# A state-space and mixture-of-experts layer on eight cores: weight casts moved to GpSimd, the first chunk fed from its casts' buffers, the second expert product and the step-size delta placed later

**Profiler page.** How to read it: one execution, slowest core, us unless ns; L and a number is a source line. 1 busy time by engine, 2 the same in 40 slices (tenths; PEclk the granted TensorE clock), 3 DMA queues, 4 the chain that set the end, 5 groups by cost and what they waited for, 6 DMA issues and landing times.

```text
span 2812.9 us, 35393 instructions; the slowest of 8 cores (2778.6 to 2812.9 us)
## 1 busy us (share of the span) xinstructions
PE 1819.3 (65%) x10204; PEld 939.5 (33%) x10204; DVE 2052.8 (73%) x1738; ACT 1621.7 (58%) x2390; POOL 944.4 (34%) x659
## 2 busy tenths in 40 slices
PE   0165445555466667767777777778857886747685
PEld 0132222222233333333333344434434443324353
DVE  3421587785789989989998987778868787767710
ACT  1134656556566678777876766666757665634300
POOL 1000000000124445545542354355454552233530
PEclk9977767767788889989998989889989898967677
DMA  7887766546753365455446465856767757637787
GB/s 224 232 234 215 221 202 197 179 132 196 242 148 114 110 197 166 143 178 181 139 152 199 141 212 163 264 170 219 222 208 232 213 184 236 182 116 208 224 261 203
DMA packets 239063, 538.64 MB, mean 191 GB/s; under 512 B 22304, under 2 KB 131915, under 8 KB 212764
## 3 DMA queue, kind: packets, MB, share of 16 engines
q1 hardware_dynamic: 194748, 318.48, 35.8%
q0 software_dynamic: 32608, 154.99, 19.5%
q10 hardware_dynamic: 11520, 62.92, 7.1%
HBM read 424.42 MB, written 112.49 MB: 191 GB/s over the span
## 4 chain that ended last, share of the span: by engine, by line
PE 28%; ACT 20%; DVE 18%; issue 15%; DMA 14%; SPq 3%; ACTq 1%; POOL 1%; DVEq 1%; POOLq 0%
DVE P L1121 10%; PE B L560 9%; PE PA L560 9%; PE PB L560 9%; ACT dA L863 6%; DMA wo<-d_wout 3%; DMA wo<-w_w 2%; ACT L917 2%; DMA Cb<-d_bc 2%; ACT ys L999 2%; DVE P L1129 2%; DMA ov_a<-x 2%; ACT L969 1%; ACT xst L960 1%; DMA Bb<-d_bc 1%
## 5 line engine op out<-in xcount | busy, mean ns | idle before, releaser
L1121 DVE TENSOR_TENSOR_SCAN P<-dA,P 128x2057 bf16<-128x2057 f32 x256 | 1136.1, 4438 | 72.0 <-ACT dA L863 67.8
L863 ACT ACTIVATE dA<-delta,A_neg 128x512 f32<-128x512 f32 x1024 | 653.4, 713 | 24.3 <-DVE P L1121 13.7
L1499 POOL COPY cz<-P 128x8 bf16<-128x8 bf16 x112 | 105.1, 938 | 1080.3 <-DVE P L1121 1080.3
L560 PE MATMUL B<-P,ident 128*128 128x512 bf16 x1024 | 326.5, 450 | 167.6 <-DVE P L1129 152.2
L1477 POOL DMA_INDIRECT w<-d_w,widx x92 | 337.9, 3673 | 188.2 <-PE PA L560 87.1
L1110 DVE TENSOR_TENSOR P<-u,Bb 128x2048 bf16<-128x2048 bf16 x256 | 306.5, 1197 | 69.7 <-DMA Bb<-d_bc 69.7
L1129 DVE TENSOR_TENSOR P<-P,Cb 128x2048 bf16<-128x2048 bf16 x256 | 314.2, 1227 | 12.5 <-DMA Cb<-d_bc 12.4
L560 PE MATMUL B<-xnt,win 128*128 128x512 bf16 x1024 | 293.8, 437 | 17.5 <-ACT xpr L932 10.6
L894 ACT ACTIVATE xzh<-B 128x512 bf16<-128x512 f32 x128 | 75.5, 590 | 369.8 <-PE B L560 358.9
L560 PE MATMUL PA<-w,hT 128*128 128x512 bf16 x512 | 150.7, 447 | 103.9 <-ACT hT L969 49.3
L560 PEld LDWEIGHTS B<-P,ident 128*128 128x128 bf16 x1024 | 104.1, 110 | 325.6 <-issue 269.5
(11 more groups left out here) (197 smaller groups left out, 2800.9 us busy)
## 6 DMA issues: line engine op xcount, KB each, us to landing
wo<-d_wout SPq DMA_DIRECT2D x48, 1024.0 KB
win<-d_win SPq DMA_DIRECT2D x128, 256.0 KB
wo<-w_w ACTq DMA_DIRECT2D x32, 1024.0 KB, 8.1
d_ys<-yo SPq DMA_DIRECT2D x92, 256.0 KB
ov_a<-x SPq DMA_DIRECT2D x32, 512.0 KB, 8.0
cdt<-d_cd SPq DMA_DIRECT2D x128, 128.0 KB
d_w<-ys ACTq DMA_DIRECT2D x32, 512.0 KB, 4.9
Bb<-d_bc SPq DMA_DIRECT2D x32, 512.0 KB
```

The lines of the kernel that those rows point to most:

```text
L560: return pe.matmul(out, lhsT, rhs, start=first, stop=end, skip_group_check=True)
L863: op = act.activation(sb["dA"][:, (Q % 3) * QW + n * SEG + 2:(Q % 3) * QW + (n + 1) * SEG], sb["delta"][:, (s % 2) * T:(s % 2 + 1) * T], A ...
L1121: dve.tensor_tensor_scan(P, sb["dA"][:, (Q % 3) * QW:(Q % 3) * QW + QN], P, 0.0, ALU.mult, ALU.add).then_inc(*up("sc", Q))
L1499: gp.tensor_copy(view(sb["cz"], Q % 32 * 10 + 1, [[10, 2], [2, 4]]), view(sb["P"], (Q % 4) * QW + SEG, [[QW, 2], [SEG, 4]])).then_inc(*up( ...
```

**Old kernel.**

| what | value |
|---|---|
| time, median of 3 (lowest to highest) | 2806.31 us (2797.43 to 2811.27) |
| the profiled execution's own time, and its span | 2814.46 us, 2812.9 us |
| spans of the 8 cores | 2778.6 to 2812.9 us |
| VectorE, TensorE, ScalarE, GpSimd busy | 73%, 65%, 58%, 34% |
| DMA, mean | 191 GB/s |
| VectorE busy in 265 to 300, 300 to 700, 1000 to 1500, 1500 to 2000 us | 15%, 75%, 94%, 81% |
| DMA share in 0 to 300 us | 0.71 to 0.82, 205 to 235 GB/s |

**Task.**

```python
# per core: x is (4096, 1024) float32
xn = layernorm(x)
xz = (xn @ in_proj_w.T).T              # 2048 channels x 4096 positions
x_, z = split(xz);  x_ = silu(dwconv4(x_));  z = silu(dwconv4(z))
dtr, Bm, Cm = split(x_proj_w @ x_)     # 64, 16, 16 rows
delta = softplus(dt_proj_w @ dtr + dt_proj_b)
h[t] = exp(delta*A) * h[t-1] + (delta*x_) * Bm[t]     # 1024 channels x 16 states
s = (concat(sum_n h*Cm + D*x_, z)).T @ out_proj_w.T
# feed-forward on xn: 8 experts of width 512, the best 2 of each token, and a shared one
g = silu(sum_k w_k * expert_k(xn) + shared(xn));  expert(x) = gelu(x@W1+b1)@W2+b2
out = x + s * g
```

**Change tried.** Six things change together.

1. The late casts go from ScalarE to GpSimd, as 80 pieces of 128x1024 in two alternating halves of `wo` and `ys3`, four a step in steps -8 to 11; GpSimd issues their loads and stores, and waits for each load in its own order. The setting of the scan's columns in `dA` moves behind the first 28 of them.
2. The first chunk's projection reads its weights for the tiles 0 to 7 from the buffers that the early casts wrote, its convolution taps from `dA`, and the normalised rows from copies that ScalarE puts straight into `xnt`; the loads back from DRAM for these are gone. The shared expert's first weights are cast directly into `w1` and `w2`.
3. Six tiles of `x` are loaded at the start; the constants go through ScalarE's queue. The row groups 3 and 4 move from steps -5 and -3 to -2 and -1, the early casts are spread over steps -9 to -4.
4. The second product of each feed-forward job (`w2`, and `yo`) runs one step after its first, with two `hT` buffers. The jobs run from step -3 without the gap at step 1.
5. `delta` (VectorE) moves from behind the first scan of a step to behind its third, and softplus works in the `delta` buffer; the second convolution goes ahead of the post pieces of its quarter.
6. The post pieces move one step later, and so does the last step (68 to 69).

```diff
-FIRST, END = -11, 68
-LN_AT = {-9: 0, -8: 1, -7: 2, -5: 3, -3: 4}
+FIRST, END = -11, 69
+LN_AT = {-9: 0, -8: 1, -7: 2, -2: 3, -1: 4}
-MOE_AT = dict(zip(list(range(-4, 1)) + list(range(2, 59)), range(len(JOBS))))
+MOE_AT = dict(zip(range(-3, 59), range(len(JOBS))))
-EARLY_AT = {-10: (0, 1), -9: (2, 3), -7: (4, 5, 6, 7), -6: (8, 9, 10, 11)}
+EARLY_AT = {-9: (0, 1), -8: (2, 3), -7: (4, 5), -6: (6, 7), -5: (8, 9), -4: (10, 11)}
-LATE = [(w, e, h) for e in range(8) for w in ("w1", "w2") for h in range(2)] \
-    + [("wout", q, h) for q in range(4) for h in range(2)]
-LATE_AT = {s: range(3 * (s + 4), min(3 * (s + 4) + 3, len(LATE))) for s in range(-4, 10)}
+LATE = [(w, e, h) for e in range(8) for w in ("w1", "w2") for h in range(4)] \
+    + [("wout", q, h) for q in range(4) for h in range(4)]
+LATE_AT = dict(zip(range(-8, 12), [range(k, k + 4) for k in range(0, len(LATE), 4)]))
...
-        a_ = 33 + 3 * p_
-        places = ((a_ - 1, 3), (a_, 1), (a_ + 1, 1), (a_ + 1, 3), (a_ + 2, 1), (a_ + 2, 3), (a_ + 3, 3))
+        a_ = 34 + 3 * p_
+        places = ((a_ - 1, 3), (a_, 0), (a_ + 1, 0), (a_ + 1, 2), (a_ + 1, 3), (a_ + 2, 2), (a_ + 2, 3))
     else:
-        a_ = 59 + p_ - 8
+        a_ = 60 + p_ - 8
...
         def pe_in_proj(pe, jb):
-            pe.wait_ge(*at("win%d" % sl, jb))
+            if jb < 8:
+                pe.wait_ge(*at("ca", jb // 2))
+                w = early_cast(jb // 2)[:, sl * 1024:(sl + 1) * 1024]
+            else:
+                pe.wait_ge(*at("win%d" % sl, jb))
+                w = sb["win"][:, sl * 1024:(sl + 1) * 1024]
             if jb % 16 == 0:
-                pe.wait_ge(*at("xnt", c))
+                if c:
+                    pe.wait_ge(*at("xnt", c))
+                else:
+                    pe.wait_ge(*at("xTe", 5))
...
         def pe_step(pe, s):
-            m = MOE_AT.get(s)
+            m, mp = MOE_AT.get(s), MOE_AT.get(s - 1)
...
+                if w == 2 and jobs:
+                    pe_conv(pe, jobs[1])
                 for piece in POST.get((s, w), ()):
                     pe_post(pe, piece)
...
                 elif w == 2:
-                    if jobs:
-                        pe_conv(pe, jobs[1])
-                    if m is not None:
-                        pe_w2(pe, m, 0)
+                    if mp is not None:
+                        pe_w2(pe, mp, 0)
                 else:
-                    if m is not None:
-                        pe_w2(pe, m, 1)
+                    if mp is not None:
+                        pe_w2(pe, mp, 1)
...
         def act_gelu(act, m):
-            if m:
-                act.wait_ge(*at("w2", m - 1, 1))
+            if m >= 2:
+                act.wait_ge(*at("w2", m - 2, 1))
...
         def act_step(act, s):
-            if casts:
-                act_cast(act, casts[0])
...
-            if len(casts) > 1:
-                act_cast(act, casts[1])
...
-            if m is not None:
-                act_yo(act, m, 0)
-            if len(casts) > 2:
-                act_cast(act, casts[2])
+            if mp is not None:
+                act_yo(act, mp, 0)
...
-                if q == 0 and 0 <= s + 1 < NS:
+                if q == 2 and 0 <= s + 1 < NS:
                     dve_delta(dve, s + 1)
...
+        def gp_late(gp, k):
+            if k == 0:
+                gp.wait_ge(*at("b1d", 2))
+                gp_late_load(gp, 0)
+                gp_late_load(gp, 1)
+            gp.wait_ge(*at("lb%d" % (k % 2), k))
+            if k >= 2:
+                gp.wait_ge(*at("sb%d" % (k % 2), k - 2))
+            out = sb["ys3"][:, (k % 2) * 1024:(k % 2 + 1) * 1024]
+            gp.tensor_copy(out, sb["wo"][:, (k % 2) * 2048:(k % 2 + 1) * 2048].bitcast(F32)
+                           ).then_inc(*up("cb", k))
+            gp.wait_ge(*at("cb", k))
+            gp.dma_start(out=late_piece(dr, k), in_=out).then_inc(*up16("sb%d" % (k % 2), k))
+            if k + 2 < len(LATE):
+                gp_late_load(gp, k + 2)
...
         def gp_step(gp, s):
+            late = list(LATE_AT.get(s, ()))
...
                 if w % 2 and 0 <= s + 1 < NS:
                     gp_carry_in(gp, 4 * s + 3 + w)
+                if late:
+                    gp_late(gp, late[w])
...
             for s in range(FIRST - 1, END + 1):
+                if s == -1:
+                    gp_scan_columns(gp)
                 gp_step(gp, s)
```

More of the change, by code:

```diff
@@ L269, in early_cast, with wait_early_p, x_tile, x_event @@
         def early_cast(k):
-            return sb["P"][:, (k % 4) * 2048:(k % 4 + 1) * 2048]
+            if 4 <= k < 8:
+                return sb[("w1", "w2")[k // 2 - 2]][:, (k % 2) * 2048:(k % 2 + 1) * 2048]
+            if 8 <= k < 10:
+                return sb["dA"][:, 4096 + (k - 8) * 1024:4096 + (k - 7) * 1024].bitcast(BF16)
+            return sb["P"][:, (k % 4 if k < 4 else k - 10) * 2048:(k % 4 + 1 if k < 4 else k - 9) * 2048]
+        def wait_early_p(eng, Q):
+            k = 10 + Q if Q < 2 else Q
+            eng.wait_ge(*at("sa%d" % k, k))
+            if Q >= 2:
+                eng.wait_ge(*at("ip", 2 * k + 1))
+        def x_tile(t):
+            if t == 5:
+                return sb["delta"][:, :]
+            if 2 <= t < 5:
+                return sb["xc"][:, (t - 2) * 2048:(t - 1) * 2048].bitcast(F32)
+            return sb["ov_a"][:, (t % 2) * 1024:(t % 2 + 1) * 1024]
+        def x_event(t):
+            return "xf%d" % t if t < 6 else "xl%d" % (t % 2)
+        def late_piece(where, k):
+            w, e, h = LATE[k]
+            cols = slice(h * 1024, (h + 1) * 1024)
+            return where[w][e, :, cols] if w == "wout" else where[w][e * 128:(e + 1) * 128, cols]
+        def wait_late(eng, n):
+            for k in (n - 2, n - 1):
+                eng.wait_ge(*at("sb%d" % (k % 2), k))
         def piece_of(where, w, *which):
@@ L301, in sp_w1_shared @@
                 sp.wait_ge(*at("w1", m - 1))
-            else:
-                sp.wait_ge(*at("sa0", 4))
-                sp.wait_ge(*at("sa1", 5))
+                for k in (4, 5):
+                    sp.wait_ge(*at("sa%d" % k, k))
+                sp.dma_start(out=sb["w1"][:, :], in_=dr["w1"][8 * 128:9 * 128, :]).then_inc(*up16("w1s", m, 0))
+            else:
                 sp.wait_ge(*at("b1d", 2))
-            sp.dma_start(out=sb["w1"][:, :], in_=dr["w1"][8 * 128:9 * 128, :]).then_inc(*up16("w1s", m, 0))
             sp.dma_start(out=sb["b1t"][:, :], in_=dr["b1"][8, :, :]).then_inc(*up16("w1s", m, 1))
@@ L311, in sp_w2_shared @@
                 sp.wait_ge(*at("w2", m - 1, 1))
-            else:
-                sp.wait_ge(*at("sa2", 6))
-                sp.wait_ge(*at("sa3", 7))
+            for k in (6, 7):
+                sp.wait_ge(*at("sa%d" % k, k))
             sp.dma_start(out=sb["w2"][:, :], in_=dr["w2"][8 * 128:9 * 128, :]).then_inc(*up16("w2s", m))
         def sp_win(sp, jb):
-            if jb >= 2:
+            if jb < 8:
+                return
+            if jb >= 10:
                 sp.wait_ge(*at("ip", jb - 2))
-            if jb < 16:
-                k = jb // 2 if jb < 8 else 4 + jb // 2
-                sp.wait_ge(*at("sa%d" % (k % 4), k))
+            if jb < 24:
+                k = 4 + jb // 2 if jb < 16 else jb // 2 - 8
+                sp.wait_ge(*at("sa%d" % k, k))
             sp.dma_start(out=sb["win"][:, (jb % 2) * 1024:(jb % 2 + 1) * 1024],
@@ L326, in sp_cd @@
         def sp_cd(sp, jb):
-            if jb >= 2:
+            if jb < 8:
+                return
+            if jb >= 10:
                 sp.wait_ge(*at("cv", jb - 2))
-            if jb in (0, 8):
-                sp.wait_ge(*at("tap", jb // 8))
+            if jb in (8, 16):
+                sp.wait_ge(*at("tap", jb // 8 % 2))
             sp.dma_start(out=sb["cdt"][:, (jb % 2) * 512:(jb % 2 + 1) * 512],
@@ L344, in sp_x_rows @@
         def sp_x_rows(sp, t):
[L345 to L348, removed]
+            if t >= 6:
+                sp.wait_ge(*at("xn", t - 2 if t >= 8 else t - 6))
+            sp.dma_start(out=x_tile(t), in_=ap["x"][t * 128:(t + 1) * 128, :]
+                         ).then_inc(*up16(x_event(t), t))
         def sp_post_first(sp, p):
@@ L407, in sp_early, with sp_bc, sp_bc_rows @@
                          ).then_inc(*up16("la%d" % (k % 4), k))
+        def sp_bc(sp, c):
+            sp.wait_ge(*at("bce", c))
+            sp.dma_start(out=dr["bc"][c % 2, :, :], in_=sb["xpr"][64:96, :]).then_inc(*up16("bcd", c))
+        def sp_bc_rows(sp, c, s):
+            sp.wait_ge(*at("bcd", c))
+            if c == 0:
+                sp.wait_ge(*at("ca", len(EARLY) - 1))
+            for nm, row, done in (("Bb", 0, "dbx"), ("Cb", 16, "hc")):
+                for q in range(4):
+                    if c:
+                        sp.wait_ge(*at(done, 4 * s + q))
+                    sp.dma_start(out=sb[nm][:, q * 4 * T:(q + 1) * 4 * T].rearrange(
+                        "p (n t) -> p n t", n=4),
```

(87 more changed lines are left out.)

80 lines of the change are left out of this document (30 added, 50 removed).

**Outcome.** Run time went up by 8.2%.

The changed kernel takes 3033.24 us (median of 4 runs, 3022.02 to 3047.6) against 2801.87 us before: a ratio of 1.0824, with a 95% interval of 1.0768 to 1.088. It is 8.2% slower. In some executions the cores of one die have a lower granted clock than the others and take some per cent longer; ratios leave these executions out, and the last experiment, where five of six executions were of that kind, is read on the cores of the other die.

What follows compares the result with a forecast made beforehand. GpSimd's half pieces were to bound the start, in-order TensorE steps 33 to 58. Savings 70 + 35 + 40 + 20 - 17 = 148 us against 2806 us, with 13 us kept for contention, gave 2671 us, between 2590 and 2765 us.

Steps and rivals of the forecast that it cites:

- behind the third scan much of it returns as a wait for dA, and I count 20 us: VectorE ahead of delta: of 174.4 us idle, mostly TensorE's lateness, much returns as waits for dA; 20 us saved.
- The second product one step later: TensorE from step 9: no more waits for gelu (49.3 and 40.4 us idle); 40 us saved, as bank waits take over.
- the step's shift: End of the kernel: a sixth step after the last scan costs 26 us, less about 9 us: 17 us lost.
- The start: Before the first scan: 28 half pieces at 4.6 us bound it; first scan near 230 us, not 301.5: 70 us saved.
- Steps 0 to 9, without the casts on ScalarE: ScalarE loses some 27 casts of 1.92 us and their load waits; scans there waited for its exponentials: 35 us saved.
- The tail: After the last scan: five steps take 128 us, 26 us each, so a sixth step costs 26 us.
- The 9 us to be had from one step without its post piece: Step 59: gains about 9 us without its post piece, set against the 26 us of the sixth step.
- GpSimd's casts beside VectorE: Contention between GpSimd's casts and VectorE: 13 us kept as a loss.
- The rival named in the prediction: GpSimd's load waits: 9.6 us a half piece, first scan near 355 us, carries delayed, 2840 us; slower by over 0.5%: 0.07.

Runs made afterwards that it cites:

- the last experiment: Changed kernel with delta behind the first scan, and also each job's second product, yo and stores back in its first product's step: 2837.29 us, median of six, no ratio.

**Why the prediction was wrong.**

The forecast was 2671 us, 4.8% faster; the kernel took 3033 us, 8.2% slower. The measured loss has one main cause: `delta`, which reads PSUM bank `B1`, was moved from behind the first scan of a step to behind the third, and TensorE's first convolution of the step, which writes to the same bank, is due before that point in TensorE's fixed order and now waits for it. With `delta` alone put back the kernel took 2822 us, a ratio to the kernel before of 1.005 instead of 1.082; with `delta` alone moved in the kernel before, that one became 6.3% slower; and with `delta` left late but the bank freed by ScalarE the ratio fell to 1.011.

**The step that failed: "behind the third scan much of it returns as a wait for dA, and I count 20 us" saved.** The prediction saw that VectorE's 174.4 us of idle time ahead of `delta` was a symptom of TensorE's lateness, and that it would come back ahead of the scans. In steps 32 to 55 that is what happened: 118.1 us of waits for softplus went and 93.3 us of waits for `dA` came. But in steps 8 to 31, where VectorE had waited 21.4 us in all for softplus and `dA`, it now waited 136.6 us for `dA`. Two things wait for `delta`: the exponentials need its value, and TensorE's next convolution needs its bank. The prediction priced only the first, and put the second at nothing without a reason. The trace before had the second one in it: TensorE's convolutions had sat 24.1 us for `delta` when it stood behind the first scan. Behind the third scan they sat 337.6 us for it. In one step of the changed kernel TensorE stood 8.47 us for the bank, ScalarE then did copy, gelu and silus before the exponentials, and the next step's first scan started 16.2 us after `delta` where VectorE had half of that to do. This repeats, since the third scan of that step again sets the next `delta`. Steps 8 to 31, where VectorE had been the busiest engine, went from 787.0 to 925.0 us; with `delta` put back they took 793.2 us, and with `delta` alone moved in the kernel before 925.4 us. Steps 32 to 55 went from 869.0 to 968.4 us, of which putting `delta` back gives 49.6 us; the places of the output projection's pieces, below, give the rest.

**How far the bank, how far the lateness.** With the bank freed once ScalarE's first softplus operation had read it, and `delta` still late, the ratio was 1.011; with the bank still shared but the convolution moved behind the second projection in TensorE's order it was 1.012. Both are 0.6 to 0.7 points slower than with `delta` behind the first scan, near the width of the intervals. So the late `delta` by itself, for which 20 us of gain were counted, gave none: with the bank freed the kernel still stood at 1.011 against 1.005 (as the mean span of the eight cores, 2824 against 2797 us). The bank's place in TensorE's order makes it a loss of 7.7 points. The Trainium skill, page "PSUM — Partial Sum Buffer", The four PSUM rules, says that the output of one matmul takes no more than one bank, and its Specifications (TRN2) give 8 banks a partition; in this kernel all 8 are named (four single ones and two pairs), so none was free for `delta`'s input alone. Whether it would do better in one of the three other single banks was not tried.

**The second product one step later: predicted 40 us saved, measured nothing.** Its wait for gelu did fall, from 89.7 to 5.6 us of TensorE's idle time. But in steps 8 to 31, with `delta` put back, the time was 793.2 us against 787.0 before: VectorE was busy for 731.8 us of them, and TensorE waits elsewhere (over the whole span 199.5 us for the scan's products, 152.2 us before). In steps 32 to 55, where the prediction had TensorE set the pace and placed the gain, 907.7 us with the product put back in its own step stand against 909.3 us with it one step later (means over four and over eight cores, `delta` behind the first scan in both), and the whole kernel took about 10 us less with it put back. The term was read from TensorE's idle time, and that time did not come back as a shorter step.

**The post pieces: not in the sum at all but for the step's shift.** The change also moved the eight early pieces into adjacent quarters of a step. With one buffer for 1 MB of output weights the load cannot run beside the product, and a piece waited 15.75 us for it. With `delta` and these quarters both put back the kernel took 2758 us (ratio 0.983), against 2822 us with `delta` alone. This was a second loss of 2.2 points, readable in the diff: the seven places stand there, and the prediction did not cost them. With both losses undone the change is worth 1.7%, where 4.8% were forecast.

**The start: predicted 70 us saved, measured 40 us.** The first scan started at 261.4 instead of 301.5 us. The prediction had 28 half pieces of the casts on GpSimd bound the start, 4.6 us each from 85 us on. They took from 55.2 to 240.5 us, 6.6 us each: the casts are short (1.04 us in the median), the loads took 10.3 us to land in the median of all 64. The DMA share was 0.95 to 0.96 from 100 to 265 us where it had been 0.71 to 0.77. The chain of waits, with start and duration, shows what the start now hangs on:

```profile
215.35 27.60 DMA ov_a<-x
243.05 1.30 DVE bnst L1193 x2
...
244.63 0.75 DVE delta L1176
```

A 512 KB load of `x` took 27.60 us while the DMA engines were full, and VectorE, in order, sat in front of its statistics with the first `delta` behind them, which the prediction did not have. The cast work had left ScalarE, but its bytes were pressed into a shorter time. All this is read from the traces; no run varied the start alone.

**Steps 0 to 9, without the casts on ScalarE: predicted 35 us saved, measured 31 us in steps 0 to 7** (405.5 to 374.3 us, with `delta` put back; in the changed kernel itself the late `delta` took it back, 408.2 us). The size is right. The kind is half right: the scans' waits for the exponentials fell by 15.5 us there, from 43.1 to 27.6 us, and the rest came from other waits of VectorE, so the agreement is in part luck.

**The tail: predicted 26 us for one step more behind the last scan, measured 35.2 us** from the last scan's start to the end (132.7 to 167.9 us); 24 to 33 us in the kernels with `delta` put back. The 9 us to be had from one step without its post piece are there or more in steps 56 to 63 of the changed kernel (15 us) and within 3.3 us of nothing with `delta` put back.

**GpSimd's casts beside VectorE: kept 13 us, measured about 8 us**: the first products and the scans were busy 5.2 and 3.1 us longer in all; the longest product took 1994 ns against 1324 before. The Trainium skill, page "SBUF — State Buffer", SBUF: two separate sides, says that GpSimd and VectorE share a port pair that one instruction holds whole, the other then blocking, where VectorE's instruction has two inputs in SBUF and GpSimd's reads SBUF. The trace agrees both ways: a cast that began 0.09 us behind the start of a scan of 4.44 us took 5.18 us, to 0.83 us past the scan's end, and scans that began while a cast ran took up to 5.09 us. Only 9 of the 80 casts took over 1.1 us, so it cost little.

**The rival named in the prediction** had GpSimd wait for its loads so long that the first scan comes at 355 us, for 2840 us in all. The first scan came at 261.4 us. The kernel was slower, as that rival said, but not by its mechanism.

**What to carry to other kernels.**

Before a reader of a PSUM bank is moved later, look for the next writer of that bank in TensorE's order and for what stands behind it there: the move holds up all of that, not only the consumers of the value. A wait that vanishes ahead of one instruction is a gain only if the loop through the other engines gets shorter; follow the loop once round, from the moved instruction to its next occurrence, and compare it with the busiest engine's own work in that time. And check each place in a schedule table against the reload time of the single buffers that it uses.

**What the runs showed of the hardware.**

- A plain cast of 128x1024 from float32 to bf16 on GpSimd took 1.04 us in the median, and 5.179 us at worst, when it began just behind the start of a scan on VectorE; ScalarE had needed 1.91 us for twice that, so the two are near each other per element (0.52 us per 64 K elements on GpSimd, 0.48 us on ScalarE).
- With the queues busy 0.95 of the time the core moved 248 to 264 GB/s from 100 to 265 us, against 205 to 223 GB/s at 0.71 to 0.77 before, and a 512 KB load of `x`, which before landed after 8.0 us in the median and 20.0 us at most, landed after up to 27.6 us.
- TensorE's granted clock was lower where it idled more: 0.79 to 0.80 over the span of the changed kernel against 0.83 to 0.85 before, and 0.79 against 0.91 in 1000 to 1500 us. In the step shown above TensorE did nothing from 1326 to 1334 us; from 1334 to 1341 us the granted clock was 0.59, mostly the 1.2 GHz level, and the eight matmuls of the projection took 3.58 us, against 1.90 us before at a granted clock of 1.00 (1303 to 1308 us). Part of the loss in those steps is therefore slower matmuls, which followed from the wait. How much was not separated; with `delta` moved in the kernel before, 6.3% were lost at 0.82 over the span.
